# Narrow attention: TensorE's order in pairs, four probability tiles and four staging buffers

### What does this kernel compute?

```python
q = q.reshape(b, s, h, d)          # S = 2048, 16 heads, d = 8
scores = jnp.einsum('bqhd,bkhd->bhqk', q, k) * d ** (-0.5)
scores = jnp.where(_mask(s)[None, None], -jnp.inf, scores)      # causal
attn = jax.nn.softmax(scores, axis=-1)
ctx = jnp.einsum('bhqk,bkhd->bqhd', attn, v).reshape(b, s, e)
...
scores = scores + lambda_attn * delta                           # second attention alone
```

### What does the change do?

TensorE goes through a head in 20 steps. Each issues two scores; every other step up to the 16th has two of the 18 maxima slots (17 pairs and the turn); 8 of the steps apply two key tiles. The probability ring has four tiles where it had three, the staging of queries and keys four buffers where it had three. Scores still go through three banks, two ahead, and the maxima through two pairs of banks. The point at which ScalarE copies the turned maxima follows the new order.

```diff
@@ -412,18 +412,19 @@
                 joined.passed(CH)
 
 
-        pieces, maxima_steps = pieces_of_head(), maxima_of_head()
-        NP, NM = len(pieces), len(maxima_steps)
-        AHEAD, SRING, PRING, BUFS = 2, 3, 3, 3
+        pieces, steps_of_maxima = pieces_of_head(), maxima_of_head()
+        NP, NM = len(pieces), len(steps_of_maxima)
+        AHEAD, SRING, PRING, BUFS = 2, 3, 4, 4
         EARLY = 6
         SHIFT = len(pairs) * rows
         KROWS = SHIFT + PARTS
         CTXB, MAXB = 3, 4
         first_piece = {t: min(n for n in range(NP) if pieces[n][0] == t) for t in range(TT)}
         last_piece = {t: max(n for n in range(NP) if pieces[n][0] == t) for t in range(TT)}
-        blocks = [sum(m for _, _, m in pieces[:n + 1]) // P for n in range(NP)]
-        pushed = [(NM + 1) * b // blocks[-1] for b in blocks]
-        TURN_STEP = next(n for n in range(NP) if pushed[n] > NM + 1 - EARLY)
+        NSTEP = NP // 2
+        apply_steps = {last_piece[t + 1] // 2: t for t in range(0, TT, 2)}
+        maxima_at = list(range(0, NM + 1, 2))
+        assert len(apply_steps) == TT // 2 and EARLY % 2 == 0 and NM % 2 == 1 and maxima_at[-1] < NSTEP
 
         def copies(limit):
 
@@ -572,7 +573,7 @@
                             pe.wait_ge(turn_out.sem, turn_out.base + h)
                         elif j >= 2:
                             pe.wait_ge(max_out.sem, max_out.base + NM * h + j - 1)
-                        two = maxima_steps[j]
+                        two = steps_of_maxima[j]
                         for half, (runs, hidden) in enumerate(two):
                             if hidden:
                                 nc.tensor.matmul(ps[:, at + half, :], w["identb"][:, :], w["mask_qk"][:, :, :],
@@ -613,20 +614,20 @@
                     for n in range(AHEAD):
                         score(0, n)
                     for h in range(H):
-                        done = 0
-                        for n in range(NP):
-                            m = n + AHEAD
-                            if m < NP:
-                                score(h, m)
-                            elif h + 1 < H:
-                                score(h + 1, m - NP)
-                            while done < pushed[n]:
-                                head, r = divmod(EARLY - 1 + done, NM + 1)
-                                if h + 1 + head < H:
-                                    slot(h + 1 + head, r)
-                                done += 1
-                            if n == last_piece[pieces[n][0]]:
-                                apply(h, pieces[n][0])
+                        for step in range(NSTEP):
+                            for m in (2 * step + AHEAD, 2 * step + AHEAD + 1):
+                                if m < NP:
+                                    score(h, m)
+                                elif h + 1 < H:
+                                    score(h + 1, m - NP)
+                            if step in maxima_at:
+                                for done in (step, step + 1):
+                                    head, r = divmod(EARLY - 1 + done, NM + 1)
+                                    if h + 1 + head < H:
+                                        slot(h + 1 + head, r)
+                            if step in apply_steps:
+                                for t in (apply_steps[step], apply_steps[step] + 1):
+                                    apply(h, t)
 
                 @block.scalar
                 def _(act):
@@ -654,7 +655,7 @@
                                                  ACT.Exp).then_inc(exped.sem, 1)
                             if n == 0 and h:
                                 take_context(h - 1)
-                            if n == TURN_STEP + AHEAD and h + 1 < H:
+                            if n == 2 * (NM + 1 - EARLY) + AHEAD and h + 1 < H:
                                 take_turn(h + 1)
                     take_context(H - 1)
```

### What does the profiler show before the change?

One profiled execution on the slowest core, in us unless ns is written; L12 is line 12 of the kernel. 1 busy time (PEld: TensorE's weight loads), 2 busy tenths in 40 slices (PEclk: granted clock), 3 DMA queues, 4 the chain that ended last, 5 costly groups with the idle time before them and its releaser, 6 DMA issues. The chain is left out here.

```text
span 3913.2 us, 49445 instructions
## 1 busy us (share of the span) xinstructions
PE 3275.3 (84%) x15263; PEld 981.8 (25%) x15263; DVE 2780.0 (71%) x3745; ACT 2138.6 (55%) x3405; POOL 1505.4 (38%) x1327
## 2 busy tenths in 40 slices
PE   2899981559999668888886699999999999999996
PEld 1222220212222221111114233333333333333333
DVE  4777748467777349999996577776777777767675
ACT  1567660326666449999994144444444444444443
POOL 1111115201111100000002177777777777777772
PEclk7899985769999765555557599999999999999997
DMA  3111102211111021111200000000000000000000
GB/s 118 38 41 50 41 22 114 65 49 52 47 48 45 25 45 16 14 18 12 18 6 1 0 1 1 1 1 1 1 1 1 1 1 1 1 1 1 1 1 11
DMA packets 72314, 88.92 MB, mean 23 GB/s; under 512 B 47477, under 2 KB 57720, under 8 KB 70841
## 3 DMA queue, kind: packets, MB, share of 16 engines
q1 hardware_dynamic: 72088, 86.23, 8.7%
q0 software_dynamic: 32, 0.00, 0.0%
HBM read 67.97 MB, written 17.83 MB: 22 GB/s over the span
## 5 line engine op out<-in xcount | busy, mean ns | idle before, releaser
L1542 POOL TENSOR_TENSOR wi_acc<-wi_acc,wi_pr 128x1024 f32<-128x1024 f32 x448 | 1098.3, 2471 | 195.3 <-ACT wi_pr L1743 194.1
L1743 ACT ACTIVATE wi_pr<-ps,wi_undo 128x1024 f32<-128x1024 f32 x512 | 567.9, 1113 | 752.7 <-PE ps L1568 723.1
L1801 DVE TENSOR_REDUCE wi_pmax<-ps 128x1 f32<-128x512 f32 x1088 | 717.4, 687 | 251.1 <-PE ps L1602 244.5
L653 ACT ACTIVATE na_pr<-ps 128x512 f32<-128x512 f32 (+3 forms) x1280 | 612.8, 535 | 289.6 <-PE ps L538 286.2
L692 DVE TENSOR_REDUCE na_pmax<-ps 128x8 f32<-128x1024 f32 x480 | 580.9, 1220 | 220.5 <-PE ps L586 213.1
L1039 PE MATMUL ps<-di_qs,di_ks 72*128 72x512 bf16 x1024 | 529.0, 621 | 89.0 <-ACT ps L1067 27.7
L1050 DVE TENSOR_REDUCE di_m_head<-ps 128x1 f32<-128x1024 f32 x512 | 580.6, 1210 | 16.6 <-PE ps L1039 14.3
L1577 PE MATMUL ps<-wi_pr,wi_v 128*64 128x512 f32 x2048 | 567.1, 633 | 12.8 <-DVE wi_ou L1838 12.8
L1067 ACT ACTIVATE ps<-ps,di_m_head 128x1024 f32<-128x1024 f32 x512 | 557.1, 1088 | 27.1 <-DVE di_m_head L1050 27.1
L522 POOL TENSOR_SCALAR_AFFINE_SELECT na_pr<-na_pr 128x128 f32<-128x128 f32 x512 | 149.6, 292 | 888.0 <-ACT na_pr L653 883.2
L538 PE MATMUL ps<-na_qs,na_ks 75*128 75x512 bf16 (+7 forms) x1280 | 390.3, 362 | 21.5 <-ACT na_pr L653 11.4
(11 more groups left out here) (274 smaller groups left out, 2989.3 us busy)
## 6 DMA issues: line engine op xcount, KB each, us to landing
q_parts<-na_qp SPq DMA_DIRECT2D x9, 512.0 KB, 3.8
k_parts<-na_kp SPq DMA_DIRECT2D x9, 512.0 KB, 4.1
na_qs<-q_parts SPq DMA_DIRECT2D x48, 96.0 KB
na_ks<-k_parts SPq DMA_DIRECT2D x48, 96.0 KB
bf_tu<-f_up SPq DMA_DIRECT2D x1, 4608.0 KB, 17.8
bf_td<-f_down SPq DMA_DIRECT2D x1, 4608.0 KB, 28.2
di_qs<-dq_parts SPq DMA_DIRECT2D x144, 32.0 KB
di_ks<-dk_parts SPq DMA_DIRECT2D x144, 32.0 KB
```

The costliest lines, as they stand in the source:

```text
L653: nc.scalar.activation(pr[:, (h * TT + t) % PRING, q:q + m], ps[:, (h * NP + n) % SRING, 0:m], ACT.Exp).then_inc(exped.sem, 1)
L1542: nc.gpsimd.tensor_tensor(part, so_far, pr[:, n % RING, :], ALU.add).then_inc(summed.sem, 1 + (n == 3) * NH)
L1743: nc.scalar.activation(pr[:, n % RING, :], ps[:, slot(n):slot(n) + 2, :].rearrange("p a b -> p (a b)"), ACT.Exp, scale=undo[:, b:b + 1]).t ...
L1801: nc.vector.tensor_reduce(pmax[:, j:j + 1], take(e0 + j, first), AX.X, ALU.max).then_inc(took_v.sem, 1)
```

### What were the times without the change?

| | |
|---|---|
| median time of 3 runs | 3912.43 us (3911.54 to 3929.42) |
| profiled execution, its own time | 3914.91 us |
| its span in the trace | 3913.2 us |
| TensorE busy over the span | 3275.3 us (84%) |
| VectorE, ScalarE, GpSimd busy | 71%, 55%, 38% |
| score matmuls of the narrow attentions | the first at 115.8 us, the last at 1308.5 us, 1280 in all |
| score matmuls between 200 and 500 us | 421 (294 + 42 + 43 + 42 of the four widths) |
| TensorE busy and granted clock, 200 to 400 us | 194.44 us, 1.00 |

### Faster or slower?

New time over old: 1.007, so slower.

The changed kernel takes 3944.38 us, median of 4 runs (3942.64 to 3947.36), beside 3915.94 us (3911.54 to 3929.42) before: a ratio of 1.007, 95% interval 1.0046 to 1.0094. It is 28 us slower; the span of the profiled execution grew from 3913.2 to 3942.9 us, 29.7 us.

A forecast was written before the change was run, and what follows sets the result against it. TensorE was taken to set the pace in both narrow attentions, 28.5 us a head. Saving 2.6 us a head in switches, less 0.5 given back, left 2.1, 67 us in all: 3846 us, range 3805 to 3905.

The forecast's parts named there:

- The delay of the first shift: Start of each attention: the fourth staging may delay the first shift a few us, which is inside the range.
- The saving: TensorE in both narrow attentions: 26 fewer switches of kind, about 0.10 us each, save 2.6 us a head, 83 us over 32.
- What longer bursts give back: Heads of both narrow attentions: paired key tiles and paired maxima give back 0.5 us a head, leaving 2.1 us saved.
- The two mechanisms that the prediction named: Two key tiles (1.06 us each) outlast ScalarE's exponentials in hand; two maxima pairs ask VectorE 2.4 us against 2.2 of ScalarE.
- The way to the other side: ScalarE starves 0.5 us longer at 8 tile pairs, 4.0 us a head: 45 us slower, 3957 us; slower by over 0.5%: 0.10.
- The fourth probability tile and the fourth staging buffer: Probability ring and query/key staging: they only keep the bursts from waiting for space; no saving of their own was counted.

### Why was the prediction wrong?

**Main cause of the measured outcome.** The fourth staging buffer brought twelve more DMAs at the start of each attention, issued ahead of the one DMA (the shift: the turned maxima into the query rows) that every score waits for. The first score came 24.0 and 26.6 us after the first turn in the two attentions, where it came 8.9 and 10.5 us after it before the change: 31.2 us more, where the whole growth of the span is 29.7 us. With those DMAs issued behind the shift, and nothing else altered, the starts were 8.1 and 11.4 us and the kernel took 3919 us (1.0022 of the time before, against 1.007). With TensorE's old order and four buffers the same move took the kernel from 3932 to 3900 us. In the heads the change gained next to nothing: the new order lost what it was to save, and the fourth buffer gave a little back.

**The delay of the first shift, forecast as a few us inside the range.** This step failed. The effect was named and not sized, although the trace of before had what was needed: twelve staging DMAs go out in about 16 us when the queue is full (85.6 to 101.4 us for the third head), and the first turn was at 106.9 us. One more such group has to end some 10 us past the turn, and its transfers stand ahead of the shift's. By the Trainium skill, "DMA: Bandwidth & Descriptors", section "Queues, rings and completion order", each DMA engine takes the descriptors of a ring in ring order. The trace agrees as far as it goes: the first score, which waits for the shift, started 15.0 us after the shift's issue behind the twelve, and 8.2 us after it before the change.

**The saving: 26 of 59 switches at 0.10 us each, 2.6 us a head.** The count is right by the traces, and the price is right where nothing waits: in the changed kernel too a score of 512 columns and the maxima behind it start 0.31 us apart, two scores 0.23 us. What it is worth in a whole head isn't shown. In a head from the middle TensorE was busy 27.78 us before and 26.35 us after, 1.4 us less and not 2.6 us; it may be that a switch beside a wait saves nothing. A run with the key tiles applied one at a time, 9 switches more a head, took 0.94 and 0.59 us a head longer, which looks like the price; but its granted clock fell in most heads, and in those at 1.00 the head was 0.14 us shorter. The Trainium skill, "TensorEngine Tiling (Array Packing)", section "Key Properties", says that a change of tiling mode drains TensorE; here the score and the two kinds of work around it use different tilings, and from a score of 512 columns to the maxima behind it the starts are 0.32 us apart, where two scores are 0.22 us apart. That the drain is what fills the 0.10 us no run shows.

**What longer bursts give back: 0.5 us a head, so that 2.1 us are saved.** This step failed by the most in size. At four buffers and a granted clock of 1.00 a head in the middle took 28.95 us in the new order and 28.58 us in the old: 0.4 us longer, not 2.1 us shorter. If the 2.6 us are right, 3.0 us a head were given back; by busy and idle time alone TensorE gained 1.4 us and idled 1.8 us longer (2.60 us a head where it idled 0.80 us). (Over all heads the new order took 28.77 and 28.57 us and the old one 28.15 and 28.16 us.) The two mechanisms that the prediction named are the right ones, with one sized far too small. The larger is the two maxima pairs in a row. Each needs a reduction of 1.22 us on VectorE, and there are two pairs of banks. TensorE put both in one step and waited for VectorE, and in the next step it had no maxima to do between the scores and waited for ScalarE. The pairs of key tiles cost something as well: split, the head at a clock of 1.00 got 0.14 us shorter with 9 more switches, so that at 0.10 us a switch the pairs had given back about 1.0 us (an estimate). That the kernel with split tiles was 23 us slower lies in the clock, which was granted at 0.93 between 150 and 450 us where it was 0.98 with the tiles in pairs. The timeline of the changed kernel shows the second maxima pair held, then two scores and two tiles in a row, then ScalarE out of scores for 1.30 us:

```profile
313.07 0.39 PE L587 MATMUL ps<-na_ks,na_qs 64*128 64x512 bf16 x1
...
313.46 0.09 PEld L587 LDWEIGHTS ps<-na_ks,na_qs 64*128 64x128 bf16 x1 [0.30 <-DVE na_pmax L693]
...
313.79 0.60 PE L539 MATMUL ps<-na_qs,na_ks 75*128 75x512 bf16 x2
...
314.33 1.92 PE L557 MATMUL ps<-na_pr,na_vs 128*32 128x512 f32 x16
...
316.61 1.57 ACT L654 ACTIVATE na_pr<-ps 128x512 f32<-128x512 f32 x3 [1.30 <-PE ps L539]
```

With the maxima spread, one pair in each of 18 steps, scores and tiles still paired, the head in the middle took 27.64 us instead of 28.96 us in spite of 13 more switches, and the kernel 3876 us. At 0.10 us a switch that is 2.6 us a head given back by the pairs of maxima, an estimate; with the 1.0 us of the tiles it comes to more than the 3.0 us in all, so the two can't simply be added, or the switches are worth less. The wait for VectorE ahead of the maxima fell from 89.7 to 49.1 us in the first attention, and the scores' wait for ScalarE from 146.0 to 92.2 us. How much of the gain belongs to each of the two can't be told, as both moved together.

**The way to the other side: 4.0 us a head lost at the pairs of tiles, against 2.6 us saved, 3957 us.** The time came near to it, but by luck: this way holds nothing of the start, and the head in the middle got 0.4 us longer, not 1.4 us.

**The fourth probability tile and the fourth staging buffer, held to do no more than keep the bursts from waiting for space.** Wrong for the staging buffer. In the old order it shortened the 15 heads of the second attention by 15.4 us, since maxima of a coming head had waited for their staging and the granted clock had fallen in three heads; in the new order, three buffers made that attention's heads 31.89 us long. The 4.8 us that it seemed to save in the first attention were one head in which the granted clock was 0.76 in the trace of before and 1.00 in the other. Over the two times 15 heads the new order, with its fourth probability tile, cost 9.2 and 6.1 us and the buffer with that head saved 20.2 us, which leaves 4.9 us less. What the fourth probability tile does by itself wasn't tried.

### What carries over to other kernels?

Another buffer is paid for where it is first filled: look for the small transfer on the critical path that goes out behind the fill in the same queue, and put it ahead. Group the work of the engine that sets the pace by kind only as far as the engine at the other end of a small ring can take the group; here the pairs of maxima cost 1.3 us a head more than single ones. The fastest kernel kept scores and key tiles in pairs; single tiles beside single maxima weren't tried. Look at the granted clock of a stretch before its length is read: the run with single tiles came out within 1 us of what 0.10 us a switch makes of it (3942 us), and it was the clock. When a change has several parts, price each by the trace, for here a loss at the start, a loss in the order and a gain in the heads nearly hid one another.

### What did the runs show of the hardware?

SyncE took 1.06 us to issue one of these staging DMAs, and at times 2.4 us, while much was queued, and 0.67 to 0.74 us when little was. A shift of three 4 KB DMAs landed 1.7 us after its issue in the middle of the attention; behind staging the first score, which waits for it, started 8.2 and 15.0 us after the shift's issue.

With key tiles applied one at a time the granted clock fell from 2.4 to 1.2 GHz for 3.4 us or more in 23 of 26 heads. Ahead of one such fall TensorE was busy 1.90 of 2.80 us. A head with a fall of 3.4 us took 30.2 to 30.5 us, and one without 28.8 us.
